# Row-max chunks of both halves as pairs in two neighbouring PSUM banks, one VectorE instruction for two banks

## The edit

A ring user of the maxima pass is now a pair: the same chunk of both halves, in two neighbouring banks that begin at an even one. TensorE writes both, and one VectorE reduction reads both. Other users still take one bank; where the next pair would begin at an odd bank, that bank is skipped. The number of ring users in a unit's maxima pass falls from 52 to 26, placed at every second position of the order.

```diff
-A_PER_UNIT = LT * 2 * (GROUPS * FULL_CHUNKS + 1)
+A_PER_UNIT = LT * (GROUPS * FULL_CHUNKS + 1)
...
-UNIT = A_PER_UNIT
+UNIT = E_PER_UNIT
...
         for n in range(A_PER_UNIT):
-            add(UNIT * g + n + 0.5, "max", b, u, n)
+            add(UNIT * g + 2 * n + 1.5, "max", b, u, n)
...
-SLOT_OF = {item: n for n, item in enumerate(USERS)}
+
+
+def banks():
+
+    of, before, last, here = {}, {}, {}, 0
+    for item in USERS:
+        size = 2 if item[0] == "max" else 1
+        here += here % size
+        of[item] = here % RING
+        before[item] = [last[k] for k in range(of[item], of[item] + size) if k in last]
+        for k in range(of[item], of[item] + size):
+            last[k] = item
+        here += size
+    return of, before
+
+
+BANK_OF, BEFORE = banks()
...
-                    here = SLOT_OF[item]
-                    if here >= RING:
-                        kind, b, u, n = USERS[here - RING]
+                    for kind, b, u, n in BEFORE[item]:
                         if kind == "max":
                             pe.wait_ge(max_done, A_PER_UNIT * (UNITS * b + u) + n + 1)
...
-                    out = next_slot("max", batch, u, n)
-                    rows = slice(SPLIT * half, SPLIT * (half + 1))
...
+                    next_slot("max", batch, u, n)
+                    at = BANK_OF["max", batch, u, n]
+                    for half in range(2):
+                        out = p_ring[:, at + half, :]
+                        rows = slice(SPLIT * half, SPLIT * (half + 1))
...
-                    sc = slot("max", batch, u, n)
+                    at = BANK_OF["max", batch, u, n]
+                    pair = p_ring[:, at:at + 2, :]
                     if hh < GROUPS:
-                        ins = dve.tensor_reduce(max_part[:, lt, half, hh, k:k + 1], sc, AX.X, ALU.max)
+                        ins = dve.tensor_reduce(max_part[:, lt, :, hh, k], pair, AX.X, ALU.max)
```

More of the change, by code:

```diff
@@ L314, in max_chunk @@
             lt, rest = divmod(n, A_PER_UNIT // LT)
-            hh, rest = divmod(rest, 2 * FULL_CHUNKS)
-            return lt, hh, rest // 2, rest % 2
+            return lt, *divmod(rest, FULL_CHUNKS)
         def slot(*item):
-            return p_ring[:, SLOT_OF[item] % RING, :]
+            return p_ring[:, BANK_OF[item], :]
         def score_tile(j):
@@ L576, in row_max @@
                 def row_max(batch, u, n, masked):
-                    lt, hh, k, half = max_chunk(n)
+                    lt, hh, k = max_chunk(n)
                     if n == 0:
@@ L585, in row_max @@
                         mask_in(batch)
-                    out = next_slot("max", batch, u, n)
-                    rows = slice(SPLIT * half, SPLIT * (half + 1))
[L588 to L595, removed]
+                    next_slot("max", batch, u, n)
[3 more added lines that the diff above has]
+                        rows = slice(SPLIT * half, SPLIT * (half + 1))
+                        if hh < GROUPS:
+                            pieces = [(0, hh, BANK * k, BANK * (k + 1))]
+                        else:
+                            pieces = [(SHORT * h, h, BANK * FULL_CHUNKS, S) for h in range(GROUPS)]
+                        for c, h, s0, s1 in pieces:
+                            mm = pe.matmul(out[:, c:c + s1 - s0], q_t[rows, u, h, lt * P:(lt + 1) * P], k_t[rows, u, s0:s1],
+                                           start=True, stop=not masked)
+                            if masked:
+                                mm = pe.matmul(out[:, c:c + s1 - s0], ident_f[:], masks[batch % 2][:, lt, s0:s1], start=False, stop=True)
                     mm.then_inc(max_full, 1)
@@ L838, in row_max @@
                     dve.wait_ge(max_full, A_PER_UNIT * g + n + 1)
-                    sc = slot("max", batch, u, n)
+                    at = BANK_OF["max", batch, u, n]
+                    pair = p_ring[:, at:at + 2, :]
                     if hh < GROUPS:
-                        ins = dve.tensor_reduce(max_part[:, lt, half, hh, k:k + 1], sc, AX.X, ALU.max)
+                        ins = dve.tensor_reduce(max_part[:, lt, :, hh, k], pair, AX.X, ALU.max)
                     else:
-                        ins = dve.tensor_reduce(max_part[:, lt, half, :, FULL_CHUNKS],
-                                                sc[:, 0:GROUPS * SHORT].rearrange("p (h s) -> p h s", h=GROUPS), AX.X, ALU.max)
+                        ins = dve.tensor_reduce(max_part[:, lt, :, :, FULL_CHUNKS],
+                                                pair[:, :, 0:GROUPS * SHORT].rearrange("p a (h s) -> p a h s", h=GROUPS), AX.X, ALU.max)
                     ins.then_inc(max_done, 1)
```

## The program it belongs to

```python
q = hidden_state @ Wq + bq
k = encoder_hidden_state @ Wk + bk
v = encoder_hidden_state @ Wv + bv
q = q.reshape(b, l, KVH, GROUPS, HD).transpose(0, 2, 3, 1, 4)
...
scores = jnp.einsum('bkgld,bksd->bkgls', q, k) * scale
scores = scores + encoder_attention_mask[:, :, None, :, :]
attn = jax.nn.softmax(scores, axis=-1)
out = jnp.einsum('bkgls,bksd->bkgld', attn, v)
```

## The kernel as it stood

| | |
|---|---|
| time, median of 3 runs | 973.54 us (972.22 to 975.16) |
| the profiled execution: its time | 974.65 us |
| the profiled execution: its span | 972.9 us |
| PE (TensorE) busy | 858.3 us, 88% of the span |
| DVE (VectorE) busy | 739.4 us, 76% |
| ACT (ScalarE) busy | 567.0 us, 58% |
| L841, DVE, row maxima of a 512 chunk, x768 | 478.6 us busy |
| L593, PE, matmuls of the maxima pass, x1024 | 253.7 us busy |

### One profiled run, no edit

How to read it: one execution, slowest core, us unless ns; L and a number is a source line. 1 busy time by engine, 2 the same in 40 slices (tenths; PEclk the granted TensorE clock), 3 DMA queues, 4 the chain that set the end, 5 groups by cost and what they waited for, 6 DMA issues and landing times. The chain is left out here.

```text
span 972.9 us, 13692 instructions
## 1 busy us (share of the span) xinstructions
PE 858.3 (88%) x5179; PEld 358.8 (37%) x5179; DVE 739.4 (76%) x1339; ACT 567.0 (58%) x1062; POOL 127.1 (13%) x179
## 2 busy tenths in 40 slices
PE   3399999999999899999989999999876989966878
PEld 3232333222324222222422222222134556745666
DVE  3498778798887978988788898999006877858656
ACT  3512866887885788788578887777862131110122
POOL 2100000000000000000000000000702533543100
PEclk9655999999999999999999999999997799988889
DMA  8702000011100002010000000000000000000001
GB/s 312 232 1 87 2 2 1 2 32 49 69 1 2 1 1 80 2 69 2 1 2 1 2 1 2 2 1 1 1 1 1 0 1 1 1 1 0 1 0 44
DMA packets 18027, 24.50 MB, mean 25 GB/s; under 512 B 2972, under 2 KB 16424, under 8 KB 17960
## 3 DMA queue, kind: packets, MB, share of 16 engines
q1 hardware_dynamic: 17528, 23.40, 7.1%
q10 hardware_dynamic: 432, 0.20, 0.1%
HBM read 22.35 MB, written 1.05 MB: 24 GB/s over the span
## 5 line engine op out<-in xcount | busy, mean ns | idle before, releaser
L841 DVE TENSOR_REDUCE max_part<-p_ring 128x1 f32<-128x512 f32 x768 | 478.6, 683 | 61.8 <-PE p_ring L593 53.3
L735 ACT ACTIVATE probs<-p_sc 128x512 f32<-128x512 f32 (+1 forms) x832 | 434.3, 600 | 123.2 <-PE p_sc L625 123.1
L593 PE MATMUL p_ring<-k_t,q_t 64*128 64x512 bf16 (+1 forms) x1024 | 253.7, 349 | 16.5 <-DVE max_part L841 10.2
L625 PE MATMUL p_sc<-q_t,k_t 64*128 64x512 bf16 (+1 forms) x832 | 244.4, 391 | 18.5 <-ACT probs L735 12.9
L645 PE MATMUL p_pv<-probs,v_aug 128*32 128x512 f32 (+1 forms) x1664 | 224.9, 613 | 0.1
L625 PEld LDWEIGHTS p_sc<-q_t,k_t 64*128 64x128 bf16 (+1 forms) x832 | 61.9, 94 | 298.1 <-ACT probs L735 229.2
L593 PEld LDWEIGHTS p_ring<-k_t,q_t 64*128 64x128 bf16 x1024 | 73.6, 98 | 86.2 <-DVE max_part L841 49.6
L453 POOL TENSOR_TENSOR max_split<-neg_max,zeros 128x16 bf16<-128x16 f32 x16 | 3.5, 220 | 506.7 <-DVE neg_max L851 506.7
L645 PEld LDWEIGHTS p_pv<-probs,v_aug 128*32 128x32 f32 (+1 forms) x1664 | 32.9, 108 | 59.9 <-ACT probs L735 48.5
L1473 DVE TENSOR_TENSOR_SCAN states<-w_all,states,kv_in 128x256 f32<-128x256 f32 x64 | 48.6, 831 | 0.3
L1115 PE MATMUL bank<-mixed,w_t 128*128 128x256 f32 x128 | 35.0, 423 | 7.4 <-issue 7.4
(11 more groups left out here) (172 smaller groups left out, 791.8 us busy)
## 6 DMA issues: line engine op xcount, KB each, us to landing
mask<-in_mask_Bx1xSxS_ff_dram SPq DMA_DIRECT2D x4, 1601.0 KB, 9.0
ctx_nat<-in_ctx_dram SPq DMA_DIRECT2D x4, 1536.0 KB
probs<-in_mask_Bx1xSxS_ff_dram SPq DMA_DIRECT2D x1, 1601.0 KB, 17.1
w_nat<-in_mask_Bx1xSxS_ff_dram SPq DMA_DIRECT2D x1, 1601.0 KB, 20.5
x_bat<-in_x_dram SPq DMA_DIRECT2D x4, 256.0 KB
x_nat<-in_x_dram SPq DMA_DIRECT2D x1, 1024.0 KB
out_dram<-o_nat SPq DMA_DIRECT2D x4, 256.0 KB, 2.1
q_t<-max_t SPq DMA_DIRECT2D x32, 6.0 KB
```

The costliest lines, as they stand in the source:

```text
L593: mm = pe.matmul(out[:, at:at + s1 - s0], q_t[rows, u, h, lt * P:(lt + 1) * P], k_t[rows, u, s0:s1], start=True, stop=not masked)
L625: mm = pe.matmul(out, k_t[rows, u, t * P:t * P + r], q_t[rows, u, heads, :], start=True, stop=not masked)
L735: act.activation(probs[0:r, t_buf(u, t), score_tile(j), :], p_sc[0:r, e % SCORE_BUFFERS, :], ACT.Exp).then_inc(exp_done, 1)
L841: ins = dve.tensor_reduce(max_part[:, lt, half, hh, k:k + 1], sc, AX.X, ALU.max)
```

## Expected

The prediction took a steady tile to be bound by a loop of TensorE and ScalarE, not VectorE. A gain of 14 us less a cost of 19 us made it 5 us slower, 979 us, range 957 to 1000.

## Measured

The kernel now needs 5.5% more time.

The changed kernel takes 1026.09 us (median of 4 runs, 1024.01 to 1030.7), the kernel before 973.03 us beside it. The ratio is 1.0548 (95% interval 1.0506 to 1.059): slower by 53 us.

A forecast was written before the change was run, and what follows sets the result against it.

The forecast's parts named there:

- What bounds a plain tile: Undisturbed steady-stage tile: a loop of TensorE and ScalarE, not VectorE, takes 2.60 us and the change leaves its length.
- VectorE's saving: On VectorE, the fixed part of 384 reductions goes, saving 35 to 60 us of work in all.
- busy time over count, 623 ns: Back to back reductions on VectorE: 623 ns less 512 columns leaves about 90 ns fixed per instruction.
- The gain: Whole kernel: about 14 us, 12 from VectorE delaying TensorE less, about 2 in the first unit.
- The 2 us expected in the first unit: First unit, where only maxima are made: about 2 us of VectorE's saving falls there.
- The cost: Pairs behind about 107 single-bank users wait for the pair just before; half cost 0.35 us each, about 19 us.
- The skipped bank: Behind each single-bank user the next pair skips a bank and needs the pair just before's banks; within the 19 us.
- VectorE's order: VectorE often does preparation or output work before the pair, then needs about 1.2 us while TensorE waits; within the 19 us.
- The value matmuls hide the wait: Behind most single users over 1 us hides the skipped bank's wait, VectorE never late: 960 us; faster by over 0.3% had 0.36.

The follow-up runs named there:

- the pairs' places alone: Kernel before, one line changed: both halves of a maxima chunk issued back to back at the pair's place, everything still one bank each; 972.19 us beside 973.7 us.
- the kernel with split reductions: Changed kernel, each full pair's reduction replaced by two one-bank ones, begun after the pair is full, released once both are done; 1043.39 us, ratio 1.072.

## Looking back

### Why the prediction was wrong

The main cause of the measured outcome, 53 us slower (973.0 to 1026.1 us) where 5 us were forecast, is that the pairs turned a ring of four banks, each released alone, into a ring of two pairs. Changing only the waits, so that banks are asked for and given back in twos, took a kernel with the same places and skipped banks, but one-bank reductions, from 983.4 to 1034.5 us, 51 us. In the changed kernel TensorE matmuls stood idle 67.8 us for row-max reductions over 15 of the 16 units (from the reduction that closes the first unit's maxima to the one that closes the last's; 127 times), against 11.8 us (35 times) before. With one-bank reductions it was 20.4 us with single releases and 76.3 us with asking and releasing in twos.

- **What bounds a plain tile: right.** The prediction said that a tile without preparation is a loop of TensorE and ScalarE of 2.60 us that the change leaves alone. Such a tile took 2.61 us after, with 0.24 us of slack on VectorE.
- **VectorE's saving, put at 35 to 60 us: too high.** It was 23.1 us of busy time (739.4 to 716.3). The mean of one instruction did fall as priced (1222 ns for the pair, 1368 ns for two), but back to back instructions overlap. Four one-bank reductions that fill 2.48 us, the last 0.68 us long, start 0.60 us apart; two pair reductions that fill 2.36 us, the last 1.22 us long, start 1.14 us apart. So a pair saves about 0.06 us. What failed here is that the prediction took busy time over count, 623 ns, as the distance of starts. The Trainium skill, "Vector Engine (DVE) Microarchitecture Reference", section 5.2, puts an instruction at 1.0417 ns a column and about 75 ns after overlap. The trace agrees: 1.14 us less 1024 such columns leaves 73 ns, and 0.60 us less 512 leaves 67 ns.
- **The gain, put at 14 us: not there.** Merging the instruction was worth about 6 us in the attention (splitting the reductions again made its 15 units 655.4 us instead of 649.2), inside a kernel that had lost far more. The 2 us expected in the first unit became a loss of 6.3 us up to its closing maximum: there too preparations stand between the pairs, and VectorE's pair reductions stood idle 10.5 us for chunks (one-bank reductions before: 5.6 us) and TensorE's chunks 12.6 us for reductions (2.6 us before).
- **The cost, put at 19 us: this is the step that failed and decided it.** The prediction let half of about 107 single-bank users (preparations, turns, outputs) cost 0.35 us each, because the pair behind one needs a bank of the pair just before it. That mechanism is there: by the kernel's own order it holds for 105 pairs. But its price was an estimate without a row behind it, and only the pair's wait was priced. Over the 15 units there were 92 more waits of TensorE matmuls for row maxima than before with 56 us in them, and more than half of that stood before the single-bank users themselves. They now wait until both halves of a pair issued shortly before are reduced: together 34 us, where they had waited 4 us for a single bank. All scores behind such a wait in TensorE's queue wait too, so that ScalarE's idle time for scores rose by 31.8 us (123.1 to 154.9).
- **The skipped bank** was taken for part of the reason of that wait. By itself it explains little: skipping alone, with single releases, cost 11 us (972.2 to 983.4). Without a skip a pair behind a single-bank user would still need one bank of the pair just before it, as four banks hold a pair, a pair and nothing else; that a pair's release covers both banks is what costs. No run left the skip out and kept the pairs: this half is argued, and whether a skip costs more once releases come in twos is open.
- **VectorE's order** (a preparation's or an output's own work ahead of the pair's reduction) was named as part of the mechanism and is. Putting the maxima 1.1 positions earlier in VectorE's order took the changed kernel from 1026.1 to 997.8 us, and the kernel before from 974.9 to 965.2 us; the difference, 19 us, is what the late order costs in the changed kernel only. What makes up the remaining 33 us between the two kernels in that order wasn't split further.
- **"The value matmuls hide the wait"**, the way named to the faster side, fell: in a tile with a preparation they took 1.06 us and the next pair still waited 0.88 us for the reduction of the pair before it.

Why TensorE has to wait for the reader of a bank at all is told by the Trainium skill, "PSUM — Partial Sum Buffer", section "PSUM bank collisions raise a hardware error": two engines on one bank and quadrant of partitions at once raise an error, so PSUM is to be guarded by bank and quadrant. All kernels here wait in this way, so no run shows what breaking the rule does. In the changed kernel the merged reduction signals once, at its end, and so holds both of its banks until then.

### What to carry to other kernels

Before merging two reads of a ring into one, count how many independent releases the ring has left, and ask this for every other user of the ring too, not just the merged one: four single banks became two pairs here, and a fixed saving of 0.06 us an instruction was paid with waits of half a microsecond (67.8 us in 127). Take the saving from distances of starts of back to back instructions, not from their durations. Where a ring is short, the order in which the consumer takes its items is worth a try by itself; one number in it gave 28 us to the slow kernel and 10 us to the fast one.

### What the runs showed of the hardware

- Two 64-row matmuls of different halves and different banks run side by side. In a stretch at a granted clock of 0.50 (50 to 75 us) two of them together took what one takes (0.61 us; ends of matmuls are modelled). Four took 1.04 us, so that the second two began only 0.43 us behind the first two. Timeline of the kernel after:

```profile
56.38 0.61 PE L609 MATMUL p_ring<-k_t,q_t 64*128 64x512 bf16 x2 [0.32 <-ACT k_t L743]
...
60.95 1.04 PE L609 MATMUL p_ring<-k_t,q_t 64*128 64x512 bf16 x4 [1.78 <-DVE max_part L859]
```

  and of the kernel before:

```profile
55.62 0.61 PE L593 MATMUL p_ring<-k_t,q_t 64*128 64x512 bf16 x1
```

  So TensorE's busy time fell by 45.5 us with the change (858.3 to 812.8) and the kernel gained nothing from it. With the pairs' places alone, the chunks' matmuls were busy for 225.2 us instead of 253.7 at the same total time.
- TensorE's clock can differ between kernels in work that the edit doesn't touch. Behind the last maxima, in value and score matmuls almost alone, the kernel with split reductions was granted 0.50, the lower level of 1.2 GHz, for at least 20 us (760 to 780 us, TensorE busy for 9.2 to 9.5 of 10 us). Before it fell, TensorE had been busy for 8.61 of 10 us at 1.00. The changed kernel stayed at 0.81 to 1.00 in the same work. At 0.50 one group of value matmuls followed the other after 3.69 us, at 1.00 after 2.39 us, and the stage took 9.5 us longer (51.4 against 41.9 us). That is more than half of a 17 us difference, which the totals alone would have put down to the edit. All four runs of the kernel with split reductions had the lower mean clock (0.909 to 0.915, against 0.922 to 0.928).
